# Per-head products of causal attention on 32 rows of the array instead of on masked copies of 128 rows

### What does this kernel compute?

```python
q, k, v = jnp.split(layernorm(x) @ W_attn + b_attn, 3, axis=-1)   # 16 heads of D = 8
q = apply_p_rope(q, positions, D)
k = apply_p_rope(k, positions, D)
attn = jnp.einsum('bhqd,bhkd->bhqk', q, k) / sqrt(D)
attn = where(causal_mask, attn, finfo.min)
attn = softmax(attn, axis=-1)
y = jnp.einsum('bhqk,bhkd->bhqd', attn, v)
x = x + (y @ W_proj + b_proj)
```

### What was edited?

The products of the maxima and of the scores read only the 32 partitions of their head, of the keys and of the queries. The turned queries are copied once, without `own`, into tiles a quarter as large; `own` and its load are gone. The queries' job on bank MISC leaves the bank closed to maxima for 4 units instead of 8. In a pair of scores on the diagonal, both heads' products now come first and then both masking products, which stay on 128 rows. The semaphore of the query copies counts one per group instead of four. The diff, without the hunks that only drop `own` and its load or change the count of loads waited for from 7 to 6:

```diff
@@ -1607,7 +1607,7 @@


 JOB_GAP = {"q": 0, "acc": 4}
-JOB_UNITS = {"q": 8, "acc": 4}
+JOB_UNITS = {"q": 4, "acc": 4}


 def share_banks():
...
@@ -1688,9 +1688,8 @@


         kT = sb("kT", [P, NG, T], F32R)
-        qmT = sb("qmT", [P, NG, HG, QW], F32R)
-        qT = sb("qT", [P, 2, HG, QW], F32R)
-        own = sb("own", [P, HG])
+        qmT = sb("qmT", [P, NG, QW], F32R)
+        qT = sb("qT", [P, 2, QW], F32R)
         hi = sb("hi", [P, 4, 2 * C], F32R)
         spare = sb("spare", [P, 2 * HG * QW])
         watt = sb("watt", [P, 3 * C])
...
@@ -1937,9 +1935,7 @@
                 elif kind == "k":
                     nc.scalar.copy(kT[:, which, 512 * GO[k]:512 * (GO[k] + 1)], src).then_inc(S["c_turned"], 1)
                 else:
-                    for h in range(HG):
-                        copied = nc.scalar.activation(qmT[:, which, h], src[:, 0:QW], ACT.Identity, scale=own[:, h:h + 1])
-                    copied.then_inc(S["c_turned"], 1)
+                    nc.scalar.copy(qmT[:, which], src[:, 0:QW]).then_inc(S["c_turned"], 1)

             def high_parts(k):
...
@@ -1979,13 +1975,11 @@
                     high_parts(k)
                 out_turned(t)

-            def out_q(n, heads):
+            def out_q(n):

                 past(act, S["c_st"], 2 * KEY_BASE[n - 1] if n else 0)
                 act.wait_ge(S["c_q_tp"], n + 1)
-                for h in heads:
-                    nc.scalar.activation(qT[:, n % 2, h], ps[:, MISC, 0:QW], ACT.Identity,
-                                         scale=own[:, h:h + 1]).then_inc(S["c_q"], 1)
+                nc.scalar.copy(qT[:, n % 2], ps[:, MISC, 0:QW]).then_inc(S["c_q"], 1)

             def exps(n, kt, pair):
...
@@ -2005,13 +1999,13 @@
                 nc.scalar.copy(oT[:, 0:QW], ps[:, MISC, 0:QW]).then_inc(S["c_ot"], 1)

             K.bring_table(nc, ACT.Exp)
-            out_q(0, range(HG))
+            out_q(0)
             for s, (n, kt) in enumerate(KEY_STEPS):
                 for pair in range(2):
                     exps(n, kt, pair)
                     job = JOB_AT[s // 2]
-                    if job and job[0] == "q":
-                        out_q(job[1], (2 * (s % 2) + pair,))
+                    if job and job[0] == "q" and s % 2 == 0 and pair == 0:
+                        out_q(job[1])
             K.bring_table(nc, ACT.Sqrt)
             out_ot(0)
...
@@ -2075,7 +2069,7 @@
                 elif kind == "ot":
                     pe.wait_ge(S["c_ot"], m + 1)
                 else:
-                    pe.wait_ge(S["c_q"], HG * (m + 1))
+                    pe.wait_ge(S["c_q"], m + 1)

             def turn_queries(n):
                 wait_free(JOB_BEFORE[("q", n)])
...
@@ -2093,8 +2087,9 @@
                 width = part_width(j, part)
                 wait_free(MAX_BEFORE[unit])
                 out = ps[:, MAX_BANK[unit], :]
-                mm = nc.tensor.matmul(out[:, 0:width], qmT[:, n, h, P * j:P * (j + 1)],
-                                      kT[:, n, 512 * part:512 * part + width], start=True, stop=not last,
+                own = slice(SLOT * h, SLOT * (h + 1))
+                mm = nc.tensor.matmul(out[:, 0:width], qmT[own, n, P * j:P * (j + 1)],
+                                      kT[own, n, 512 * part:512 * part + width], start=True, stop=not last,
                                       skip_group_check=True)
                 if last:
                     mm = nc.tensor.matmul(out[:, width - P:width], K.identb[:, :], cmask[:, 0, :],
...
@@ -2110,16 +2105,17 @@
                 elif unit < 2:
                     pe.wait_ge(S["c_max"], MAX_BASE[1] + 2 * unit + 2)
                 if kt == 0:
-                    pe.wait_ge(S["c_q"], HG * n + 2 * pair + 2)
+                    pe.wait_ge(S["c_q"], n + 1)
                 if SCORE_ROOM[unit] == 2:
                     pe.wait_ge(S["c_max"], MAX_BASE[NG])
                 for a in range(2):
-                    out = ps[:, 2 * SCORE_ROOM[unit] + a, :]
-                    mm = nc.tensor.matmul(out[:, off:QW], kT[:, n, P * kt:P * (kt + 1)], qT[:, n % 2, 2 * pair + a, off:],
-                                          start=True, stop=True, skip_group_check=True)
-                    if kt >= OWN0:
-                        mm = nc.tensor.matmul(out[:, off:off + P], K.identb[:, :], cmask[:, 1, :],
-                                              start=False, stop=True, skip_group_check=True)
+                    own = slice(SLOT * (2 * pair + a), SLOT * (2 * pair + a + 1))
+                    mm = nc.tensor.matmul(ps[:, 2 * SCORE_ROOM[unit] + a, off:QW], kT[own, n, P * kt:P * (kt + 1)],
+                                          qT[own, n % 2, off:], start=True, stop=True, skip_group_check=True)
+                if kt >= OWN0:
+                    for a in range(2):
+                        mm = nc.tensor.matmul(ps[:, 2 * SCORE_ROOM[unit] + a, off:off + P], K.identb[:, :],
+                                              cmask[:, 1, :], start=False, stop=True, skip_group_check=True)
                 mm.then_inc(S["c_st"], 1)

             def weigh(n, kt):
...
@@ -2291,7 +2287,7 @@
     return {"ident": np.eye(P, dtype=f), "local_mask": local_mask(0), "own_mask": local_mask(OWN0),
             "shifts": np.eye(P, 3 * P, P, dtype=f), "rope_c": rope_c, "rope_cc": rope_cc, "rope_s": rope_s,
             "valid": by_tile(real), "key_bias": by_tile(np.where(real, 0.0, MASKED)),
-            "own": (r // SLOT == np.arange(HG)[None, :]).astype(f), "rope2_c": by_tile(c2),
+            "rope2_c": by_tile(c2),
             "rope2_s": by_tile(np.stack([-s2, s2], 1)), "causal_mask": causal}
...
```

More of the change, by code:

```diff
@@ L1742, in _ @@
             sp.dma_start(batt[:, :], dram["b_attn"].partition_broadcast(P)).then_inc(S["c_batt"], 16)
-            sp.dma_start(own[:, :], dram["own"]).then_inc(S["c_in"], 16)
             sp.dma_start(kbias[:, :], dram["key_bias"]).then_inc(S["c_in"], 16)
@@ L1749, in _ @@
             sp.dma_start(bproj[:, :], dram["b_proj"].partition_broadcast(P)).then_inc(S["c_in"], 16)
-            sp.wait_ge(S["c_in"], 16 * 7)
+            sp.wait_ge(S["c_in"], 16 * 6)
             after.load_first(sp, S)
@@ L1760, in _ @@
             nc.gpsimd.memset(ks[:, :, :, MROW + 3:], 0.0).then_inc(S["c_zero"], 1)
-            pool.wait_ge(S["c_in"], 16 * 7)
+            pool.wait_ge(S["c_in"], 16 * 6)
             nc.gpsimd.tensor_copy(ks[:, :, :, MROW + 2],
@@ L1891, in _ @@
             biased(0)
-            dve.wait_ge(S["c_in"], 16 * 7)
+            dve.wait_ge(S["c_in"], 16 * 6)
             sine(0)
```

### What does the profiler show before the change?

The page is one execution under the profiler, slowest core; times in us unless marked ns, Lnnn a source line. Parts: engine busy times, 40 slices in busy tenths (PEclk is TensorE's granted clock), DMA queues, the critical chain, the costliest instruction groups (busy, mean ns, idle before and its releaser), DMA issues. The chain is left out here.

```text
span 715.2 us, 15926 instructions; the slowest of 8 cores (708.2 to 715.2 us)
## 1 busy us (share of the span) xinstructions
PE 656.9 (92%) x5873; PEld 454.2 (64%) x5873; DVE 495.1 (69%) x1122; ACT 479.1 (67%) x1282; POOL 207.4 (29%) x149
## 2 busy tenths in 40 slices
PE   3998999999889989998998898999999998998896
PEld 1446888877554468887764885656555555676574
DVE  3896788865549958887673899987868501573763
ACT  1977988885358889998833277556666786474662
POOL 0896355321609713442110223000000000531510
PEclk9999999999999999999999999999999999999999
DMA  5702333334010033333100330000000000130310
GB/s 120 222 0 61 90 92 90 90 107 137 0 30 0 0 90 91 90 90 90 32 1 0 90 86 1 1 1 1 1 1 1 1 1 0 34 105 16 91 31 11
DMA packets 27308, 35.72 MB, mean 50 GB/s; under 512 B 8456, under 2 KB 15840, under 8 KB 26592
## 3 DMA queue, kind: packets, MB, share of 16 engines
q1 hardware_dynamic: 27232, 34.71, 17.6%
HBM read 14.58 MB, written 0.20 MB: 21 GB/s over the span
## 5 line engine op out<-in xcount | busy, mean ns | idle before, releaser
L1877 DVE TENSOR_REDUCE c_mparts<-c_ps 128x1 f32<-128x512 f32 (+2 forms) x192 | 114.9, 650 | 22.7 <-PE c_ps L2096 14.7
L1998 ACT ACTIVATE c_ks<-c_ps 128x768 f32<-128x768 f32 (+2 forms) x128 | 94.2, 773 | 47.8 <-PE c_ps L2118 38.7
L1073 ACT ACTIVATE sS<-ps,mx 128x128 f32<-128x128 f32 x304 | 106.9, 379 | 18.9 <-DVE mx L723 18.8
L547 POOL TENSOR_TENSOR ta<-qk,rc 128x1024 f32<-128x1024 f32 x32 | 75.6, 2362 | 115.2 <-DVE tb L378 94.0
L723 DVE TENSOR_REDUCE mx<-ps 128x4 f32<-128x512 f32 x76 | 49.0, 685 | 46.6 <-PE ps L1275 46.6
L1200 PE MATMUL ps<-wqkv,sS 128*128 128x512 f32 x152 | 73.7, 612 | 5.0 <-DMA qks<-in_k_scale 3.3
L2096 PE MATMUL c_ps<-c_kT,c_qmT 128*128 128x512 f32 (+2 forms) x192 | 76.1, 428 | 1.9 <-ACT c_kT L1938 0.7
L2118 PE MATMUL c_ps<-c_qT,c_kT 128*128 128x384 f32 (+2 forms) x256 | 69.0, 358 | 3.9 <-ACT c_ks L1998 1.9
L1073 ACT ACTIVATION_READ_ACCUMULATOR sS<-ps,mx 128x1 f32 x304 | 66.5, 219 | 0.0
L2118 PEld LDWEIGHTS c_ps<-c_qT,c_kT 128*128 128x128 f32 x256 | 45.1, 190 | 20.6 <-ACT c_ks L1998 16.6
L1200 PEld LDWEIGHTS ps<-wqkv,sS 128*128 128x128 f32 x152 | 27.4, 194 | 42.8 <-issue 38.1
(11 more groups left out here) (201 smaller groups left out, 1517.3 us busy)
## 6 DMA issues: line engine op xcount, KB each, us to landing
vs<-v SPq DMA_DIRECT2D x38, 256.0 KB, 2.4
ve<-v SPq DMA_DIRECT2D x76, 128.0 KB, 2.4
wqkv<-in_wqkv SPq DMA_DIRECT2D x4, 768.0 KB, 5.7
rc<-in_rope_cc SPq DMA_DIRECT2D x2, 1024.0 KB, 10.2
rs<-in_rope_s SPq DMA_DIRECT2D x2, 1024.0 KB, 13.1
w<-in_w SPq DMA_DIRECT2D x4, 341.0 KB
x_tok<-in_x SPq DMA_DIRECT2D x4, 256.0 KB, 7.3
ta<-in_local_mask SPq DMA_DIRECT2D x1, 1024.0 KB, 7.1
```

The lines of the kernel that those rows point to most:

```text
L547: nc.gpsimd.tensor_tensor(by_head(ta[:, i % 2]), by_head(qk[:, i]), rc[:, i].rearrange("p z a d -> p z (a d)").rearrange("p z (o d) -> p z ...
L1073: nc.scalar.activation(prob[:, slot(i), s, :], ps[:, score_bank(i, z), j * P:(j + 1) * P], ACT.Exp, bias=mx[:, p, s:s + 1], accum_out=rsum ...
L1877: nc.vector.tensor_reduce(mparts[:, n % 2, HG * j + h, part:part + 1], ps[:, MAX_BANK[unit], 0:width], AX_X, ALU.max).then_inc(S["c_max"], 1)
L1998: nc.scalar.activation(pr[:, step % 4, 2 * pair:2 * pair + 2, off:], ps[:, room:room + 2, off:QW], ACT.Exp, scale=float(D2) ** -0.5).then_ ...
```

### How fast was the old version?

| | |
|---|---|
| time, median of 3 runs | 734.97 us (723.54 to 739.58) |
| the profiled execution's own time | 716.95 us |
| span of the profiled core (core 2, the slowest) | 715.2 us |
| spans of all cores | 708.2 to 715.2 us |
| granted TensorE clock of the profiled core, mean | 0.990 |
| busy: TensorE products, TensorE weight loads | 656.9 us (92%), 454.2 us (64%) |
| busy: VectorE, ScalarE, GpSimd | 495.1 us (69%), 479.1 us (67%), 207.4 us (29%) |
| maxima's products (line 2096) | 192, 76.1 us |
| score products (line 2118) | 256, 69.0 us |
| products with the values (line 2136) | 512 instructions, 45.5 us |
| maxima on VectorE (line 1877) | 192, 114.9 us |
| exponentials on ScalarE (line 1998) | 128, 94.2 us |

### Did it help?

New time over old: 1.067, so slower.

The kernel took 776.13 us (median of 5 runs, 771.66 to 837.0) against 734.97 us before. The ratio is 1.067 with a 95% interval of 1.064 to 1.070: 6.7% slower. The 734.97 us are, like the 776.13, a median of 5 runs and not of 3 (723.54 to 739.58). The two medians divide to 1.056 and not to 1.067 because they also hold executions in which the cores of one die showed a lower clock than the others, and the ratio leaves these out.

What follows compares the result with a forecast made beforehand. TensorE was taken to bound 455 to 565 us, with VectorE's 88 us as floor there and ScalarE's 29.5 us in the tail. 735 less 13 (long stretch), 4 (tail) and 1 (copies) gave 717 us, range 700 to 733.

Steps and rivals of the forecast that it cites:

- set the pace in the long stretch: Between 455 and 565 us TensorE, busy 107 of 110 us, bounds the kernel; 13 us saved there.
- Products of different heads: Side-by-side heads' score products overlap: a pair falls from 0.36 to about 0.19 us, 96 long-stretch pairs give back 16 us.
- A mask: Each 128-row masking product between 32-row products, from 455 to 565 us, costs 0.2 to 0.3 us, both sides counted.
- 36 masks: Masking products behind maxima between 455 and 565 us; with transposes also named, 7 to 11 us lost in all.
- The price: Shape-switch cost, read where a product follows the products with the values: 0.50 us where its like takes 0.40.
- the clock stays at 1.0: Unstated for the whole kernel: the prediction has no clock term and counts nothing for it.
- the sum: Whole kernel: 735 less 13 (long stretch), 4 (tail) and 1 (masked copies) gives 717 us.
- the rival way to 742 us: Products do not overlap; masks pay two shape switches, adding about 11 us, partly hidden; slower by over 2%: chance 0.09.
- The single copies: Three masked query copies saved per turn, mostly beside VectorE's maxima: 1 us gained.

### Why was the prediction wrong?

The forecast was 717 us with a range of 700 to 733; the kernel took 776 us, 6.7% more than before. It was wrong in direction.

**The main cause.** Products cut to 32 rows, mixed with products on 128 rows, cost TensorE its clock. TensorE sets the pace of the causal stage, and the stage took 232 us instead of 184 at a mean granted clock of 0.65 instead of 1.00. So some 162 us of it ran at 1.2 instead of 2.4 GHz. With only the rows of the products cut to 32, and all else as before, the kernel took 792.99 us against 720.01: the rows alone bring the loss. Three amounts make it up, each an estimate from the runs.

- The clock took about 50 us. The same round of two key tiles took 6.21 us on a core at a clock of 0.50 and 4.31 us on a core at 1.00, so 0.31 us are lost in each us at half clock, and 162 us lose about 50. The stages of two other cores agree: 224 us at a clock of 0.69 and 238 us at 0.61, or 0.30 us for each us at half clock. That is as much as the stage grew by (48 us).
- The changes between 32 and 128 rows took about 28 us. There are 230 in the stage, at masks, transposes and products with the values. In the kernel before with 256 such changes added by small 32-row products, the time of the scores grew by 31.5 us over a control with the same products on 128 rows, at full clock: 0.12 us each. At half clock a change costs TensorE more: in a stretch that alternates 128 with 32 rows a product starts every 0.72 us, where products on one group of 32 rows alone start every 0.41 us.
- The overlap of the heads gave back about 30 us. This is the remainder, 50 and 28 less 48, and not measured by itself. By these estimates gains and changes about cancel at full clock, so that without the loss of clock the change would have been worth little and would not have been a loss.

What takes the clock is shown in part. In a stretch by itself, 32-row products of one group ran at a clock of 0.50 with TensorE busy throughout, while 64 rows, or four groups of 32 in turn, ran at 1.00. Alternating 128 with 32 rows also took the clock to 0.50. In the kernel's rounds without masks there are only two changes each, and there it is the rows: with nothing but the rows changed, six such rounds ran at a mean clock of 0.70 over all cores with 32 rows and of 0.99 with 64. In the rounds with masks, where changes crowd, the clock fell with 64 rows too, to 0.65 in one stretch of 17 us. Leaving out the maxima's masks brought 776 down to 758 us (ratios 1.067 and 1.046) but left the clock at 0.61 to 0.63; more products on 128 rows raised it to 0.81 and 0.91 in part of the stage, but added products and changes, and the time rose to 830.54 us.

**Step by step.**

1. TensorE was said to set the pace in the long stretch: right. The exponentials' wait for scores rose from 34.5 to 63.6 us.
2. Products of different heads were said to overlap: right. By themselves 240 products on four groups of 32 rows took 13.7 us, 0.057 us each, where 128-row products take 0.23 us each, four times as long. The Trainium skill, "TensorE: Matmul & The Clock Gate", in its part on packing small matmuls, gives 3.07 times for four row tiles of 512 columns; here the measured 4.0 decides. In the tail, at full clock, a round took 3.13 instead of 3.49 us, and in the long stretch, where a core had the full clock, 4.31 instead of 4.78 us. Both include two changes of rows.
3. A mask was said to cost 0.2 to 0.3 us more: the size was right. Product and mask took 0.52 us instead of 0.31 at full clock. The count was wrong: the forecast charged 36 masks, 7 to 11 us, and no changes at the transposes, at the products with the values, at the first group's masks or on the diagonal. The run shows 230 changes.
4. The price was read from the wrong row: the product behind those with the values took 0.50 instead of 0.40 us, which was put down to another shape. Alternating 128 by 128 with 128 by 32 costs nothing (18.3 us for 80 products, 18.2 in one shape). Only a change in the rows costs: 0.43 instead of 0.23 us from start to start. The Trainium skill, "TensorEngine Tiling (Array Packing)", under key properties, says that a change of tiling mode drains TensorE; the trace agrees for the rows and not for these columns.
5. That the clock stays at 1.0 was taken for granted: it stood in the sum as nothing, without a reason, and this is the step that failed. The runs showed 0.65 in its place, worth about 50 us. Neither the sum nor the rival way to 742 us had it. The clock was 1.00 in every stretch read before, at 93% busy or more in the scores, and a shorter busy time was taken to be pure gain.
6. The single copies were said to give about 1 us: not measured by themselves. Single copy, regrouped masks and freed bank together are worth about 3% (ratio 1.099 without them, 1.067 with them), of which 48 fewer changes are one part.

**Still open.** The same plain round got the full clock on one core and half of it on another, and no run isolates what decides that. On cores 2 and 3 the second feed-forward block ran at a clock of 0.82 to 0.83, on cores 0 and 1 at 0.98 to 1.00. On these two cores what follows the causal stage took some 8 us longer than before, but core 4, at 0.98 there, ended at 769.1 us too, against 771.4 for the slowest: at most 2.3 us of that run's time hang on it.

### What carries over to other kernels?

Count the places where neighbouring TensorE products use different numbers of rows before cutting a product to fewer rows: each costs about 0.2 us of TensorE, and 0.12 us of the kernel here, and a mask or a transpose between two small products makes two of them. Read the granted clock as well: small products can halve it for everything around them, untouched products too, and here that cost more than the changes did. By themselves, four row groups in turn kept the clock and one group alone lost it; a kernel that keeps all groups at work in long runs of products was not tried. A stretch of each shape by itself, with the clock read from the profile, settles this in one run.

### What was not expected of the hardware?

- A TensorE that is busy all the time can lose its clock: 39 products on 32 rows in 16 us, busy 16.00 us, at a clock of 0.50. On 64 rows the clock is 1.00.
- Changes in the number of rows cost 0.20 us (0.43 against 0.23 us from start to start); changes from 128 to 32 columns cost nothing.
- Neither changes nor fewer rows take the clock in every mixture: 256 changes among 128-row products left it at 1.00 in the long stretch, 64-row products with few changes too, but 64-row products with crowded changes ran at 0.65.
- The same instructions lost the clock on one core and kept it on another: a plain round took 6.21 us at 0.50 on core 3 and 4.31 us at 1.00 on core 5.
